# A gated-scan and quantised-FFN kernel on one core: the normalised x is split token by token and transposed by one DMA per tile, and the quantised levels are rounded in one ScalarE pass

## The chip, the cores and the metric

The kernel runs on one core of one Trainium2 chip. The metric is the device time of one execution in microseconds, lower is better. The time before is 1463.12 us, the median of 3 runs (1462.02 to 1464.32).

## The reference

Input x is (2, 8192, 512) in float32. Two layers follow each other, each with a layernorm before and after it and a residual sum:

```python
x = x + layernorm(attn(layernorm(x), W_zf, b_zf, W_hf, ..., W_g, b_g))
x = x + layernorm(ffn(layernorm(x), weight))

# attn: for a fast and a slow half of the 512 channels
z = sigmoid(x @ W_z + b_z);  ht = x @ W_h + b_h
h = scan over time of  h = (1 - z) * h + z * ht
return sigmoid(h @ W_g + b_g) * h

# ffn: 4-bit levels per token, ternary weights
xh = x @ Hadamard(512)
scale = clip(max|xh| per token, 1e-5) / 7
xq = clip(round(xh / scale), -8, 7) * scale
return xq @ ternary(weight).T
```

## The kernel before

The 16384 tokens are 128 **tiles** of 128 tokens by 512 features. Tiles are numbered so that 4 tiles of one sequence (a **chunk** of 512 tokens) alternate with 4 tiles of the other. The kernel is a software pipeline of **slots**: in slot s each engine does one piece of several different tiles, at fixed lags (the constants `TX = 4`, `TT = QV = -11` and so on: tile s+4 is normalised and transposed, tile s-11 is in the quantisation, the Z, H and G products belong to the chunk at s). Everything is written by hand: each engine has one instruction stream in which `slot(s, j)` lays down the pieces in a fixed order, semaphores tie the streams together, slots -5 to 23 are unrolled, then a loop of 8 slots a turn runs up to slot 119 or so, and the rest are unrolled again. From slot 128 on a shorter "ending" order is used. No scheduler moves anything, so an engine that waits at one piece holds up every piece behind it.

To be nearly as exact as float32, an operand of a matmul is kept as two float16 numbers, hi and lo = value - hi, and a product is 12 matmuls ("three": hi*hi, lo*hi, hi*lo over four 128-blocks).

The path of x before the change, for tile k = s+4, is: ScalarE normalises into the SBUF tile `xn` (`norm_x`, L452); TensorE transposes it in four float32 transposes into PSUM bank A (`x_transposed`, at L882); ScalarE copies bank A to float16 `xT_hi` (`x_hi`, L501); VectorE subtracts to make `xT_lo` (`x_lo`, L792), which stands last in its slot. The Z product at the head of a chunk waits for all four of the chunk's tiles.

The path of the levels, for tile k = s-11: VectorE takes the maximum of the Hadamard product (bank K, L741) and inverts it; ScalarE scales and adds a large constant so that the addition rounds (`levels`, L479, tile q_plus_magic); a second ScalarE pass takes the constant off and writes bfloat16 (`levels_16`, L484, tile q); TensorE transposes q (L1023), ScalarE copies it (`qT`, L509), and TensorE multiplies with the ternary weights into bank F.

Other names that the text uses: on ScalarE `state_hi` (h_hi, L522) is the last piece of a slot, `gate_sigmoid` (L445, on bank G) the first of the next, then `norm_x`, then `t_hi` (tT_hi, L459). On VectorE the slot begins with ffn_out (L704), two statistics, `t_lo` (tT_lo, L720), the aggregates (L736), `state_lo` (h_lo, L693) and `levels_max` (absmax, L741), and has the scan (h_scaled, L785) near its end. `hadamard_all` (L428) is set-up work of ScalarE that stands between `state_hi` and `gate_sigmoid` in slots 12 to 15 only.

Of the kernel before, what the change touches and what calls it, by code (L numbers as in the profile page):

```python
# [26 lines left out]
P = 128  # L27
# [9 lines left out]
MAGIC = 1.5 * 2.0 ** 23  # L37
# [17 lines left out]
def sandwich(nc, x, W_zf, b_zf, W_hf, b_hf, W_zs, b_zs, W_hs, b_hs, W_g, b_g, weight, had, out):  # L55
# [57 lines left out]
    with ExitStack() as ctx:  # L113
# [20 lines left out]
        xn = sb("xn", [P, 2, D], F32)  # L134
        xT_hi = sb("xT_hi", [P, 2, NB, D], F16)
        xT_lo = sb("xT_lo", [P, 2, NB, D], F16)
# [13 lines left out]
        q16 = sb("q16", [P, D], BF16)  # L150
# [15 lines left out]
        magic = sb("magic", [P, 2], F32)  # L166
# [26 lines left out]
        sq_z, sq_h, sq_g = (h[:, c, :, :].bitcast(BF16) for h, c in ((h_lo, 0), (h_lo, 1), (h_hi, 1)))  # L193
        ones = u2[:, 0:P]
# [30 lines left out]
        xn_ready, xT_ps, xT_hi_ready, xT_ready = sem("xn_ready"), sem("xT_ps"), sem("xT_hi_ready"), sem("xT_ready")  # L225
# [8 lines left out]
        q_ready = sem("q_ready")  # L234
# [27 lines left out]
        def _(sp):  # L262
            steps = N // BODY
# [5 lines left out]
            def load(step, place, c):  # L269

                if isinstance(step, int):
                    src, dst = x_p[c, step, :, :, :], ring[:, place, c, :, :]
                else:
                    src = x_p[c, bass.ds(step, 1), :, :, :].rearrange("a p i d -> (a p) i d")
                    dst = ring[:, bass.ds(place, 1), c, :, :].rearrange("p a i d -> p (a i) d")
                sp.dma_start(dst, src).then_inc(x_in[c], 16)

            def store(step, place, c):

                for i in range(NB):  # L280
                    sp.wait_ge(out_ready, step * BODY + (c * NB + i + 1))
                    if isinstance(step, int):
                        dst, src = out_p[c, step, i, :, :], ring[:, place, c, i, :]
                    else:
                        dst = out_p[c, bass.ds(step, 1), i, :, :].rearrange("a p d -> (a p) d")
                        src = ring[:, bass.ds(place, 1), c, i, :].rearrange("p a d -> p (a d)")
                    sp.dma_start(dst, src).then_inc(stored[i], 16)
                for i in range(NB):
                    sp.wait_ge(stored[i], step * (16 * B) + 16 * (c + 1))

            for step in range(held):
                for c in range(B):

                    if (step, c) == (0, 1):
                        sp.wait_ge(got_h, 32)
                    if (step, c) == (1, 0):
                        sp.wait_ge(got_g, 16)
                    if step:
                        sp.wait_ge(x_in[c], 16 * step)
                    load(step, step, c)  # L300
            with sp.Fori(0, steps // held - 1) as turn:
                with sp.Fori(0, held) as place:
                    for c in range(B):
                        store(turn * held + place, place, c)
                        sp.wait_ge(x_in[c], (turn * held + place) * 16 + 16 * held)
                        load(turn * held + place + held, place, c)
            for step in range(steps - held, steps):
                for c in range(B):
                    store(step, step % held, c)
# [62 lines left out]
        def _(act):  # L372
# [109 lines left out]
            def levels_16(k):  # L482
                act.wait_ge(qv_ready, k + 1)
                nc.scalar.activation(q16[:, :], qv[:, :], ACT.Identity,  # L484
                                     bias=magic[:, 1:2]).then_inc(q_ready, 1)

# [9 lines left out]
            def x_hi(k, kj):  # L496
                c, i = kj // NB, kj % NB
                act.wait_ge(xT_ps, k + 1)
                if after(k, BODY):
                    act.wait_ge(h_ps, chunk_end(k, kj) - BODY)  # L500
                nc.scalar.activation(xT_hi[:, c, :, i * P:(i + 1) * P],  # L501
                                     (pK if early(k) else pA)[:, :].rearrange("p (b t) -> p b t", b=NB), ACT.Copy)\
                    .then_inc(xT_hi_ready, 1)

            def levels_transposed(k, kj):
# [3 lines left out]
                nc.scalar.activation(qT[:, kj % 2, :], pA16 if late(k) else pT16, ACT.Copy).then_inc(qT_ready, 1)  # L509
# [15 lines left out]
            def slot(s, j):  # L525
                if active(s + Y):
                    gate_sigmoid(s + Y, (j + Y) % BODY)
                if ending(s):
# [6 lines left out]
                    if left(s + QV_END, QV):  # L535
                        levels(s + QV_END, (j + QV_END) % BODY)
                        levels_16(s + QV_END)
# [6 lines left out]
                if active(s + TT):  # L544
                    t_hi(s + TT, (j + TT) % BODY)
                if active(s):
                    z_sigmoid(s, j % NB)
# [4 lines left out]
                if active(s + QV):  # L552
                    levels_16(s + QV)
                if active(s + TN):
                    norm_t(s + TN, s, j)
                if active(s + TX):
                    x_hi(s + TX, (j + TX) % BODY)
# [533 lines left out]
```

## Time and profile before

| | |
|---|---|
| median of 3 runs | 1463.12 us |
| the profiled execution | 1464.9 us, its span 1463.1 us |
| TensorE busy | 1398.0 us (96%) |
| VectorE busy | 1311.0 us (90%) |
| ScalarE busy | 1001.9 us (68%) |
| GpSimd busy | 700.4 us (48%) |
| mean granted TensorE clock | 0.984 of full speed |
| DMA, mean share of the 16 engines | 0.13 in the middle of the run |

The busy time of an engine is the sum of the times in which it had an instruction in work; consecutive instructions overlap a little, so the distance between two starts is shorter than the duration printed. The chain of waits follows the program back from its last instruction, at each step to what released it. The timeline lists instructions in order of time, with the idle time of the engine before each in brackets and what ended it.

### The profile page before, as it was taken

The numbers are of one execution on the slowest core, as the hardware profiler recorded it, in microseconds if no ns is written. First come the engines' busy times: TensorE is split into PE (matmuls) and PEld (weight loads), VectorE is DVE, ScalarE is ACT, GpSimd is POOL, SyncE is SP. The second block draws the span as 40 slices with busy tenths as digits, with TensorE's granted clock in tenths as the row PEclk, the third lists the DMA queues.
The fourth block names the chain that finished last, engine by engine and source line by source line (L and its number), as shares of the span: only waits on it lengthen the run. The fifth ranks groups of instructions, "written<-read, shape, count | busy, mean of one in ns | idle before, by whom it ended". The sixth has DMA issues, their size and how long they took to land.

```text
span 1463.1 us, 29175 instructions
## 1 busy us (share of the span) xinstructions
PE 1398.0 (96%) x8115; PEld 770.0 (53%) x8237; DVE 1311.0 (90%) x3034; ACT 1001.9 (68%) x1566; POOL 700.4 (48%) x1646
## 2 busy tenths in 40 slices
PE   3999999999999999999999999999999999999975
PEld 1455555555555555555555555555555555555432
DVE  5778999999999999999999999999999999998875
ACT  4556777776767677676767767676777767676654
POOL 3224455555545455554545555454555545454433
PEclk8999999999999999999999999999999999999987
DMA  9000011111011111101111110111111010000011
GB/s 323 31 1 1 22 52 59 52 59 52 29 51 57 51 51 58 51 29 51 58 50 51 58 51 31 49 58 50 51 58 51 31 49 29 22 30 23 22 37 50
DMA packets 39053, 72.65 MB, mean 50 GB/s; under 512 B 2716, under 2 KB 5160, under 8 KB 38952
## 3 DMA queue, kind: packets, MB, share of 16 engines
q1 hardware_dynamic: 35328, 67.12, 12.7%
q10 hardware_dynamic: 3624, 4.53, 1.0%
q14 instruction: 80, 0.66, 0.2%
q8 instruction: 21, 0.34, 0.1%
HBM read 38.08 MB, written 33.55 MB: 49 GB/s over the span
## 4 chain that ended last, share of the span: by engine, by line
PE 87%; DVE 5%; issue 4%; ACT 2%; POOL 1%; DMA 1%; ACTq 0%; DVEq 0%; POOLq 0%
PE bankZ L924 22%; PE bankH L924 21%; PE bankG L924 21%; PE bankF L940 6%; PE bankA L882 3%; PE bankY L952 3%; PE bankT L882 3%; PE bankK L995 2%; PE bankT L1023 2%; PE bankK L996 2%; DVE absmax L741 1%; DVE h_scaled L785 1%; DMA q_plus_magic<-in_b_hs 1%; DVE tT_lo L720 1%; PE bankK L991 1%
## 5 line engine op out<-in xcount | busy, mean ns | idle before, releaser
L465 ACT ACTIVATE z<-bankZ,z_bias,z_scale 128x512 f32<-128x512 f32 x128 | 99.5, 777 | 296.4 <-PE bankZ L924 296.3
L339 POOL TENSOR_TENSOR var_eps<-mean_var,eps 128x4 f32<-128x4 f32 (+2 forms) x146 | 70.9, 486 | 462.2 <-DVE mean_var L736 461.9
L924 PE MATMUL bankZ<-xT_hi,wz_hi 128*128 128x512 f16 x512 | 195.6, 382 | 5.1 <-DVE xT_lo L792 5.1
L924 PE MATMUL bankZ<-xT_lo,wz_hi 128*128 128x512 f16 x512 | 195.8, 382 | 0.0
L924 PE MATMUL bankZ<-xT_hi,wz_lo 128*128 128x512 f16 x512 | 195.8, 382 | 0.0
L357 POOL TENSOR_TENSOR butterfly<-tn 128x256 f32<-128x256 f32 x118 | 85.7, 726 | 228.1 <-ACT tn L493 228.1
L924 PE MATMUL bankG<-h_hi,wg_hi 128*128 128x512 f16 x512 | 194.0, 379 | 0.8 <-DVE y L715 0.6
L924 PE MATMUL bankH<-xT_hi,wh_hi 128*128 128x512 f16 x512 | 194.3, 379 | 0.0
L924 PE MATMUL bankH<-xT_lo,wh_hi 128*128 128x512 f16 x512 | 194.2, 379 | 0.0
L924 PE MATMUL bankH<-xT_hi,wh_lo 128*128 128x512 f16 x512 | 194.0, 379 | 0.0
L924 PE MATMUL bankG<-h_hi,wg_lo 128*128 128x512 f16 x512 | 194.0, 379 | 0.0
L924 PE MATMUL bankG<-h_lo,wg_hi 128*128 128x512 f16 x512 | 194.0, 379 | 0.0
L785 DVE TENSOR_TENSOR_SCAN h_scaled<-one_minus_z,h_scaled,bankH 128x512 f32<-128x512 f32 x120 | 151.5, 1263 | 0.1
L704 DVE TENSOR_TENSOR ffn_out<-bankF,w_row 128x512 f32<-128x512 f32 x128 | 88.5, 691 | 66.3 <-PE bankF L940 66.2
L341 POOL TENSOR_TENSOR rsqrt<-var_eps,minus_half 128x4 f32<-128x4 f32 (+2 forms) x146 | 136.5, 935 | 11.4
L522 ACT ACTIVATE h_hi<-h_scaled 128x512 f16<-128x512 f32 x128 | 80.7, 630 | 82.4 <-DVE h_scaled L785 82.0
L940 PE MATMUL bankF<-ternary,qT 128*128 128x512 bf16 x391 | 106.9, 383 | 7.2 <-ACT qT L509 0.7
L493 ACT ACTIVATE tn<-x_ring,minus_mean_rstd,rstd 128x512 f32 (+1 forms) x128 | 103.1, 805 | 12.7 <-POOL minus_mean_rstd L350 12.7
L778 DVE SCALAR_TENSOR_TENSOR bankH<-bankH,h_bias,z 128x512 f32<-128x512 f32 x128 | 96.4, 754 | 14.7 <-PE bankH L924 12.1
L515 ACT ACTIVATE ffn_normed<-ffn_out,minus_mean_rstd,rstd 128x512 f32<-128x512 f32 x128 | 104.5, 817 | 5.8 <-POOL minus_mean_rstd L350 5.8
L452 ACT ACTIVATE xn<-x_ring,minus_mean_rstd,rstd 128x512 f32 (+1 forms) x128 | 102.8, 803 | 7.7 <-POOL minus_mean_rstd L350 7.7
L757 DVE SCALAR_TENSOR_TENSOR x_ring<-bankY,rstd,x_ring 128x512 f32 (+1 forms) x128 | 95.1, 743 | 12.7 <-POOL rstd L343 12.7
(157 smaller groups left out, 3386.5 us busy)
## 6 DMA issues: line engine op xcount, KB each, us to landing
x_ring<-in_x SPq DMA_DIRECT2D x32, 1024.0 KB, 5.3
out_dram<-x_ring SPq DMA_DIRECT2D x128, 256.0 KB, 2.0
raw_g<-in_W_g ACTq DMA_DIRECT2D x1, 1024.0 KB, 10.3
y<-in_weight ACTq DMA_DIRECT2D x1, 1024.0 KB, 5.0
y<-in_W_zf ACTq DMA_DIRECT2D x1, 512.0 KB, 7.1
y<-in_W_zs ACTq DMA_DIRECT2D x1, 512.0 KB, 8.1
y<-in_W_hf ACTq DMA_DIRECT2D x1, 512.0 KB, 9.0
y<-in_W_hs ACTq DMA_DIRECT2D x1, 512.0 KB, 9.9
```

The source lines that it names most:

```text
L341: gp.tensor_tensor(rt[:, cols_], ve[:, cols_], mhalf[:, cols_], ALU.pow).then_inc(pool, 1)
L452: nc.scalar.activation(xn[:, kj % 2, :], x_tile(k), ACT.Identity, bias=nb[:, bj, 0:1], scale=rs[:, bj, 0:1]).then_inc(xn_ready, 1)
L465: nc.scalar.activation(z_sb[:, :], pZ[:, :], ACT.Sigmoid, bias=z_bias[:, 0, b:b + 1], scale=z_scale[:, 0, b:b + 1]).then_inc(z_ready, 1)
L493: nc.scalar.activation(tn[:, :], x_tile(k), ACT.Identity, bias=nb[:, bj, 2:3], scale=rs[:, bj, 2:3]).then_inc(tn_ready, 1)
L515: nc.scalar.activation(fn[:, :], fb[:, :], ACT.Identity, bias=nb[:, bj, 3:4], scale=rs[:, bj, 3:4]).then_inc(fn_ready, 1)
L704: v.tensor_tensor(fb[:, :], pF[:, :], w_row[:, :], ALU.mult).then_inc(f_ready, 1)
L757: v.scalar_tensor_tensor(x_tile(k), pY[:, :], rs[:, bj, 1:2], x_tile(k), ALU.mult, ALU.add).then_inc(t_ready, 1)
L778: v.scalar_tensor_tensor(pH[:, :], pH[:, :], h_bias[:, b:b + 1], z_sb[:, :], ALU.add, ALU.mult).then_inc(zh_ready, 1)
L785: v.tensor_tensor_scan(hs[:, c, b, :], a_sb[:, :], pH[:, :], 0.0 if first else hs[:, c, b, D - 1:D], ALU.mult, ALU.add).then_inc(h_ready, 1)
L882: last = nc.tensor.transpose(ps[:, b * P:(b + 1) * P], src[:, b * P:(b + 1) * P], ident[:, :])
L924: last = nc.tensor.matmul(ps[:, :], *operands[n], start=n == 0, stop=n == 3 * NB - 1)
L940: last = nc.tensor.matmul(pF[:, :], qT[:, p, b * P:(b + 1) * P], tern[:, b, :], start=b == 0, stop=b == NB - 1)
```

## The change

Four things change.

1. ScalarE's `norm_x` writes bank A in PSUM in place of the SBUF tile `xn`. ScalarE's `x_hi` then makes the float16 half of the untransposed tile from it (tile `x_split`), and VectorE's `x_lo` the other half beside it.
2. A DMA transpose issued by SP turns the 128 x 1024 float16 tile (256 KB) into `xT`, eight 128 x 128 blocks. It waits for `x_lo` and for the transpose of the tile before; the Z product waits for its completion. TensorE's four transposes of x are gone.
3. The pieces move: `x_hi` from behind `norm_t` to right behind `t_hi`, and `x_lo` from the end of VectorE's slot to between `state_lo` and `levels_max`.
4. The rounding constant is changed so that the lower half of q_plus_magic is, read as bfloat16, 3 + level/64. TensorE transposes that half directly, and ScalarE's copy to `qT` scales by 64 and takes 192 off. `levels_16` is gone.

SP's stream is unrolled and now holds, per slot, one transpose and one store, and the 1 MB loads every fourth slot. The diff, cut to its core:

```diff
-MAGIC = 1.5 * 2.0 ** 23
+LEVEL_BITS = 0x4040
+LEVEL_STEP = 2.0 ** -6
+MAGIC = 1.5 * 2.0 ** 23 + LEVEL_BITS
...
+        q16 = qv[:, :].bitcast(BF16).rearrange("p (d half) -> p d half", half=2)[:, :, 0]
...
+            def x_transposed(k, kj):
+                c, i = kj // NB, kj % NB
+                sp.wait_ge(xs_ready, k + 1)
+                if after(k, 1):
+                    sp.wait_ge(xT_in, k * 16)
+                if after(k, BODY):
+                    sp.wait_ge(h_ps, chunk_end(k, kj) - BODY)
+                dst = xT[:, c, :, :, i * P:(i + 1) * P].rearrange("p h b t -> p (h b) t")
+                src = xs[:, kj % 2, :, :].rearrange("p h d -> p (h d)")
+                sp.dma_start_transpose(dst, src).then_inc(xT_in, 16)
...
             def norm_x(k, kj, b, bj):
                 stats(b)
-                if after(k, 2):
-                    act.wait_ge(xT_ps, k - 1)
-                nc.scalar.activation(xn[:, kj % 2, :], x_tile(k), ACT.Identity,
+                if isinstance(k, int) and 2 <= k < 5:
+                    act.wait_ge(xs_ready, k - 1)
+                elif after(k, 5):
+                    act.wait_ge(xs_ready, k)
+                nc.scalar.activation((pK if early(k) else pA)[:, :], x_tile(k), ACT.Identity,
...
             def x_hi(k, kj):
+                act.wait_ge(xn_ready, k + 1)
+                if after(k, 2):
+                    act.wait_ge(xT_in, (k - 1) * 16)
+                nc.scalar.activation(xs[:, kj % 2, 0, :], (pK if early(k) else pA)[:, :], ACT.Copy)\
...
             def levels_transposed(k, kj):
-                nc.scalar.activation(qT[:, kj % 2, :], pA16 if late(k) else pT16, ACT.Copy).then_inc(qT_ready, 1)
+                nc.scalar.activation(qT[:, kj % 2, :], pA16 if late(k) else pT16, ACT.Copy, scale=1.0 / LEVEL_STEP,
+                                     bias=-3.0 / LEVEL_STEP).then_inc(qT_ready, 1)
...
             def x_lo(k, kj):
+                ve_.wait_ge(xs_hi_ready, k + 1)
+                v.tensor_tensor(xs[:, kj % 2, 1, :], (pK if early(k) else pA)[:, :], xs[:, kj % 2, 0, :],
+                                ALU.subtract).then_inc(xs_ready, 1)
...
             def z_product(s, j, passes):
-                        pe.wait_ge(xT_ready, chunk_end(s, j))
+                        pe.wait_ge(xT_in, chunk_end(s, j) * 16)
...
-            def x_transposed(s, j):
-                    transposes(pK if early(k) else pA, xn[:, (j + TX) % 2, :], xT_ps)
```

VectorE's stream from `t_lo` to the inverse scale, in a slot of the full pipeline, before (line numbers of the profile):

```order
L720 TENSOR_TENSOR tT_lo<-bankT,tT_hi 128x512
L734 MEMSET carrier 128x1
L736 BN_AGGR mean_var<-bn_stats 128x2 x4
L693 SCALAR_TENSOR_TENSOR h_lo<-h_scaled,h_hi 128x512
L741 TENSOR_REDUCE absmax<-bankK 128x1
L747 TENSOR_SCALAR q_scale<-absmax 128x1
L752 RECIPROCAL q_inverse<-q_scale 128x1
```

and the same place now:

```order
L732 TENSOR_TENSOR tT_lo<-bankT,tT_hi 128x512
L746 MEMSET carrier 128x1
L748 BN_AGGR mean_var<-bn_stats 128x2 x4
L705 SCALAR_TENSOR_TENSOR h_lo<-h_scaled,h_hi 128x512
L803 TENSOR_TENSOR x_split<-bankA,x_split 128x512
L753 TENSOR_REDUCE absmax<-bankK 128x1
L759 TENSOR_SCALAR q_scale<-absmax 128x1
L764 RECIPROCAL q_inverse<-q_scale 128x1
```

`x_lo` (L803, x_split) has moved to a place between `t_lo` and the scan; before, it stood behind the scan.

ScalarE's stream from the end of one slot (h_hi) through the next, before:

```order
L522 ACTIVATE h_hi<-h_scaled 128x512
L445 ACTIVATE bankG<-bankG,raw_biases,inverse_scales 128x512
L452 ACTIVATE xn<-x_ring,minus_mean_rstd,rstd 128x512
L459 ACTIVATE tT_hi<-bankT 128x512
L465 ACTIVATE z<-bankZ,z_bias,z_scale 128x512
L479 ACTIVATE q_plus_magic<-bankK,magic,q_inverse 128x512
L471 ACTIVATE one_minus_z<-bankZ,z_bias,z_scale 128x512
L484 ACTIVATE q<-q_plus_magic,magic 128x512
L493 ACTIVATE tn<-x_ring,minus_mean_rstd,rstd 128x512
L501 ACTIVATE xT_hi<-bankA 128x4x128
L509 ACTIVATE qT<-bankT 128x512
```

and now:

```order
L537 ACTIVATE h_hi<-h_scaled 128x512
L464 ACTIVATE bankG<-bankG,raw_biases,inverse_scales 128x512
L473 ACTIVATE bankA<-x_ring,minus_mean_rstd,rstd 128x512
L480 ACTIVATE tT_hi<-bankT 128x512
L516 ACTIVATE x_split<-bankA 128x512
L486 ACTIVATE z<-bankZ,z_bias,z_scale 128x512
L500 ACTIVATE q_plus_magic<-bankK,magic,q_inverse 128x512
L492 ACTIVATE one_minus_z<-bankZ,z_bias,z_scale 128x512
L509 ACTIVATE tn<-x_ring,minus_mean_rstd,rstd 128x512
L523 ACTIVATE qT<-bankT 128x512
```

The four pieces from h_hi to tT_hi stand as before, with bank A as the target of the third; `x_hi` (L516) has moved up behind them, and the pass that wrote q is gone.

## Rows read from the trace of the kernel before

**Rows 1.** The page: busy us (share of the span) and instructions by engine
```profile
PE 1398.0 (96%) x8115; PEld 770.0 (53%) x8237; DVE 1311.0 (90%) x3034; ACT 1001.9 (68%) x1566; POOL 700.4 (48%) x1646
```

**Rows 2.** Busy us (instructions) by engine in one stretch, granted clock, DMA share, GB/s
```profile
300.00:1300.00 1000.00, 994.58 (x5913) 555.59 (x6006) 935.66 (x2161) 716.57 (x1128) 505.72 (x1127) 1.00 0.13 47
```

**Rows 3.** The chain of waits from 695 to 720 us: start, us, what
```profile
700.12 0.81 PE bankF L940 x3
...
701.81 2.16 PE bankZ L924 x10
...
707.43 0.44 PE bankA L882 x4
...
710.74 0.81 PE bankF L940 x3
```

**Rows 4.** VectorE's timeline from 699 to 711 us: start, duration, instruction
```profile
700.97 0.69 DVE L704 TENSOR_TENSOR ffn_out<-bankF,w_row 128x512 f32<-128x512 f32 x1 [0.46 <-PE bankF L940]
...
702.78 0.68 DVE L720 TENSOR_TENSOR tT_lo<-bankT,tT_hi 128x512 f16<-128x512 f32 x1
```

**Rows 5.** VectorE's timeline from 155 to 180 us (slots 14 and 15)
```profile
160.06 0.69 DVE L720 TENSOR_TENSOR tT_lo<-bankT,tT_hi 128x512 f16<-128x512 f32 x1 [0.39 <-ACT tT_hi L459]
...
160.96 0.66 DVE L693 SCALAR_TENSOR_TENSOR h_lo<-h_scaled,h_hi 128x512 f16<-128x512 f32 x1
161.54 0.68 DVE L741 TENSOR_REDUCE absmax<-bankK 128x1 f32<-128x512 f32 x1
...
166.33 1.26 DVE L785 TENSOR_TENSOR_SCAN h_scaled<-one_minus_z,h_scaled,bankH 128x512 f32<-128x512 f32 x1
...
170.94 0.69 DVE L720 TENSOR_TENSOR tT_lo<-bankT,tT_hi 128x512 f16<-128x512 f32 x1 [0.41 <-ACT tT_hi L459]
```

**Rows 6.** ScalarE's timeline from 155 to 180 us
```profile
167.62 0.63 ACT L522 ACTIVATE h_hi<-h_scaled 128x512 f16<-128x512 f32 x1 [0.55 <-DVE h_scaled L785]
168.16 0.89 ACT L428 ACTIVATE hadamard_all<-hadamard 128x128 f16<-128x128 f16 x4
168.96 0.73 ACT L445 ACTIVATE bankG<-bankG,raw_biases,inverse_scales 128x512 f32<-128x512 f32 x1
169.62 0.80 ACT L452 ACTIVATE xn<-x_ring,minus_mean_rstd,rstd 128x512 f32<-128x512 f32 x1
170.33 0.58 ACT L459 ACTIVATE tT_hi<-bankT 128x512 f16<-128x512 f32 x1
```

**Rows 7.** VectorE's timeline from 764 to 780 us, at a loop turn
```profile
774.12 0.66 DVE L792 TENSOR_TENSOR xT_lo<-bankA,xT_hi 128x512 f16<-128x512 f32 x1
775.80 0.69 DVE L704 TENSOR_TENSOR ffn_out<-bankF,w_row 128x512 f32<-128x512 f32 x1 [1.02 <-PE bankF L940]
```

**Rows 8.** VectorE's timeline from 1335 to 1400 us, slot 127
```profile
1368.81 1.26 DVE L785 TENSOR_TENSOR_SCAN h_scaled<-one_minus_z,h_scaled,bankH 128x512 f32<-128x512 f32 x1
```

**Rows 9.** DMA issues: count, KB each, median us from issue to landing
```profile
x_ring<-in_x SPq DMA_DIRECT2D x32, 1024.0 KB, 5.3
out_dram<-x_ring SPq DMA_DIRECT2D x128, 256.0 KB, 2.0
```

**Rows 10.** The chain of waits in the first 110 us
```profile
33.18 0.70 DVE xT_lo L792
...
34.01 5.28 PE bankZ L924 x12
```

**Rows 11.** The chain of waits in the last 90 us
```profile
1422.52 0.68 DVE absmax L741
...
1425.04 0.73 ACT q L484
...
1429.53 0.70 DVE absmax L741
...
1436.54 0.68 DVE absmax L741
...
1451.37 0.73 ACT q L484
```

More of the change, by code:

```diff
@@ L267, in _ @@
             out_p = out.rearrange("b (m i p) d -> b m i p d", i=NB, p=P)
[L269 to L287, printed above, removed]
+            def load(step, c):
+                sp.dma_start(ring[:, step % held, c, :, :], x_p[c, step, :, :, :]).then_inc(x_in[c], 16)
@@ L288, in store, with all_stored, refill @@
+            def store(k):
+                step, c, i = k // BODY, k % BODY // NB, k % NB
+                sp.wait_ge(out_ready, k + 1)
+                sp.dma_start(out_p[c, step, i, :, :], ring[:, step % held, c, i, :]).then_inc(stored[i], 16)
+            def all_stored(step, c):
                 for i in range(NB):
                     sp.wait_ge(stored[i], step * (16 * B) + 16 * (c + 1))
[L291 to L295, printed above, removed]
+            def refill(step, c):
+                all_stored(step, c)
+                sp.wait_ge(x_in[c], (step + held) * 16)
+                load(step + held, c)
@@ new lines, in slot, with first_loads @@
+            def slot(s):
+                if active(s + TX):
+                    x_transposed(s + TX, (s + TX) % BODY)
+                k = s + (SUM_END if ending(s) else SUM)
+                if left(k, SUM) if ending(s) else active(k):
+                    store(k)
+                    step, c = (k - 1) // BODY, (k - 1) % BODY // NB
+                    if k % NB == 0 and k > 0 and step + held < N // BODY:
+                        refill(step, c)
+            def first_loads(s):
+                if s == FIRST:
+                    load(0, 0)
+                    sp.wait_ge(got_h, 32)
+                    load(0, 1)
+                if s in range(-3, -3 + 4 * (held - 1), 2):
+                    step, c = 1 + (s + 3) // 4, (s + 3) % 4 // 2
@@ L296, in _ @@
                     if (step, c) == (1, 0):
                         sp.wait_ge(got_g, 16)
[L298 to L306, printed above, removed]
@@ L307, in _ @@
-            for step in range(steps - held, steps):
-                for c in range(B):
-                    store(step, step % held, c)
+                    sp.wait_ge(x_in[c], 16 * step)
+                    load(step, c)
+            for s in range(FIRST, LAST + 1):
+                first_loads(s)
+                slot(s)
+            for c in range(B):
+                all_stored(N // BODY - 1, c)
         @block.gpsimd
@@ L480, in levels @@
                                      scale=qi[:, kj:kj + 1]).then_inc(qv_ready, 1)
[L482 to L485, printed above, removed]
             def norm_t(k, b, bj):
@@ L496, in x_hi @@
             def x_hi(k, kj):
[L497 to L503, printed above, removed]
+                act.wait_ge(xn_ready, k + 1)
+                if after(k, 2):
+                    act.wait_ge(xT_in, (k - 1) * 16)
+                nc.scalar.activation(xs[:, kj % 2, 0, :], (pK if early(k) else pA)[:, :], ACT.Copy)\
+                    .then_inc(xs_hi_ready, 1)
             def levels_transposed(k, kj):
@@ L545, in slot @@
                     t_hi(s + TT, (j + TT) % BODY)
+                if active(s + TX):
+                    x_hi(s + TX, (j + TX) % BODY)
                 if active(s):
@@ L835, in slot @@
                     state_lo(s + HL, (j + HL) % BODY)
+                if active(s + TX):
+                    x_lo(s + TX, (j + TX) % BODY)
                 if active(s + QV):
@@ L854, in slot @@
                     scan(s, j // NB, j % NB)
-                if isinstance(s, int) and -3 <= s < 0:
-                    x_lo(s + TX - 1, (j + TX - 1) % BODY)
-                if not isinstance(s, int) or -1 <= s < N - TX:
-                    x_lo(s + TX, (j + TX) % BODY)
             run(ve_, slot, ahead)
```

40 lines of the change are left out of this document (9 added, 31 removed).

## The prediction

> **What bounds the kernel now.** I read the page first: TensorE is busy 96% of the span, VectorE 90% [rows 1]. Over the middle 1000 us TensorE is busy 994.6 us at the full granted clock (2.4 GHz) and VectorE 935.7 [rows 2]. Then the chain of waits of one slot: from one bank F product to the next is 710.74 - 700.12 = 10.62 us (10.61 in its neighbours), with no wait in it, and the four transposes of x are 0.44 us of that [rows 3]. VectorE idles for 0.46 us in front of ffn_out, until TensorE's bank F is ready [rows 4]. So TensorE sets 10.61 us a slot. A reader who stops here gives the change 0.44 us in each of some 112 slots.
>
> The second question is what would set the period if TensorE didn't. The trace answers it in slots 12 to 15, where ScalarE has set-up work (hadamard_all) between two pieces, and where VectorE waits for ScalarE in front of t_lo, 0.39 and 0.41 us [rows 5]. There is a **ring** through two engines. VectorE goes from t_lo (160.06) to the scan (166.33) without a gap: 6.27 us. The scan's end releases h_hi on ScalarE, 167.62 - 166.33 = 1.29. ScalarE then goes in order: h_hi 0.54, hadamard_all 0.80, gate sigmoid 0.66, norm_x 0.71 [rows 6], and t_hi, whose end releases the next t_lo after 170.94 - 170.33 = 0.61 [rows 5, 6]. Sum 10.88, which is exactly the distance of the two t_lo. Without hadamard_all the ring is 10.08 us, half a microsecond under TensorE's 10.61, so it is not seen in the other slots.
>
> **The change part by part.**
>
> *TensorE loses 0.44 us a slot*: its own period becomes 10.17.
>
> *VectorE's x_lo moves into the ring.* Before, it stood behind the scan, beside h_hi and the gate sigmoid on ScalarE, and cost the ring nothing. Now it stands between h_lo and absmax. It keeps its form (PSUM float32 and SBUF float16 in, float16 out) and so its length; it lasts 0.66 [rows 7]; h_lo, as long, lets the next instruction start after 161.54 - 160.96 = 0.58 [rows 5]. I take 0.60. Ring: 10.08 + 0.60 = 10.68.
>
> *norm_x writes PSUM.* In the trace the instruction with PSUM as target (gate sigmoid) takes 0.73 and hands over after 0.66; norm_x with SBUF as target takes 0.80 and 0.71 [rows 6]. Between 0 and 0.05 us is saved; I take 0.04. Ring: 10.64. Bounds: 10.63, and 10.75 if x_lo cannot overlap with its neighbours (0.67) and norm_x gains nothing.
>
> *The other moved pieces.* x_hi now stands behind t_hi on ScalarE, where the engine next waits for the Z product anyway, and x_lo comes 1.48 us after t_lo starts (160.96 - 160.06 and 0.58 [rows 5]) while x_hi ends about 0.5 us after it: no new wait. q_inverse is later by x_lo's 0.60, so q_plus_magic is later, but the pass behind it (levels_16, 0.61) is gone, and TensorE's transposes of the levels still find it ready. All else behind x_lo on VectorE (y, the sums, z times h) has TensorE as its customer, and TensorE now has 10.64 - 10.17 = 0.47 us to spare. These cost nothing; the cover is that 0.47.
>
> *The DMA transpose.* No row shows one. The nearest, a 256 KB store of plain rows, lands in 2.0 us, and a 1 MB load in 5.3 [rows 9]. A transpose has the same 256 KB in shorter pieces, so I take 3 to 5 us. What it may take: x_lo ends at t_lo + 1.48 + 0.67 = t_lo + 2.15. At a chunk's head TensorE's Z product starts 2.16 us before the Hadamard product [rows 3], which follows the next t_lo by 0.72 (its 0.67 and a hand-over): t_lo + 10.64 + 0.72 - 2.16 = t_lo + 9.20. So up to 7.05 us are hidden, and another 0.8 before absmax, which has that much slack behind the Hadamard product, is late. SP's queue: between two transposes stand one wait for a tile's sum and a store; a 1 MB load is issued in the slot after a chunk's head and is done (5.3) before the next transpose. DMA engines are 0.13 busy [rows 2], and will be about 0.25. So nothing in the steady part. The page "DMA: Bandwidth & Descriptors" of the Trainium skill (section "Latency and other measured facts") puts a DMA transpose at 261 GB/s, by which 256 KB move in an estimated 1.0 us and the sum stays; its page "VectorE: DVE Perf Modes" (section "The three transpose paths") gives 1309 ns for one 128 x 128 block, by which eight in a row would be an estimated 10.5 us. No run here shows either yet; the second is a rival below.
>
> *The loop turn.* At each turn VectorE goes from x_lo to ffn_out in 1.68 us [rows 7] where 0.60 is its length: 1.08 us of branching. Today most of it hides behind TensorE; the scans of slots 14 and 127 are (1368.81 - 166.33)/113 = 10.64 us apart [rows 5, 8], 0.03 over 10.61, or 0.25 a turn. In the new slot VectorE waits in front of t_lo for 10.64 less its own 9.86 (6.27 + 0.60 + 1.18 for the scan, whose 1.26 overlap the next by 0.08, + 702.78 - 700.97 = 1.81 for ffn_out and two statistics [rows 4]) = 0.78, which hides all but 0.30. No difference.
>
> *Start.* The first Z product starts at 34.01, right behind the last x_lo (33.18 + 0.70) [rows 10]: it now waits for a DMA, +3 us (2 to 5). Slots 1 to 11 have TensorE as the bound and lose one group of transposes each [rows 3]: 11 x 0.44 = -4.8. Slots 12 to 15 are on the ring already: +0.60 - 0.04 each, +2.2. Sum +0.4.
>
> *Steady part*, slots 16 to 123: 108 x (10.64 - 10.61) = +3.2 (bounds +2.2 and +15).
>
> *End.* The pass that wrote q is on the last chain six times, 0.73 us and a hand-over each; two of the six are shown [rows 11]. If all counted it would be -4.8. But absmax comes every 7.01 us where q is on the chain (1422.52 to 1429.53) and again every 7.01 where it isn't (to 1436.54) [rows 11], so another path of about the same length stands beside it. I take the last one in full and half of the others: -2 (0 to -4.8).
>
> **Sum**: 1464.9 + 0.4 + 3.2 - 2 = 1466.5 for the profiled execution, which is itself 1.8 over the median; so about 1465.
>
> **The rivals.**
>
> *A, the ring takes over from TensorE (0.59)*: 1465, own range 1458 to 1474. The evidence is that the ring is seen to the hundredth in slots 14 and 15.
>
> *B, the 0.44 us arrive (0.08)*: period 10.17, 1463 - 108 x 0.44 - 6.4 = about 1409. It needs the ring to be 0.5 us shorter than its rows add up to, for instance if x_lo's place cost nothing. TensorE's 96% speaks for it, rows 5 and 6 against.
>
> *C, the transpose lands late (0.15)*, slower. Place: the Z product at the head of each chunk, behind SP's transpose. It decides above 7.9 us from x_lo's end to the landing, and each microsecond beyond costs a quarter of one in each slot: 9 us give 108 x 0.27 = +30, about 1495; 10.4 give +68, about 1530. For it: the transpose's pieces are a fraction of a store's 2 KB rows. Against it: 7.9 is four times what the store of the same bytes takes.
>
> *D, the transposes themselves set the period (0.08)*: each waits for the one before, so above 10.6 us the slot is as long as a transpose. At 11.5 us from issue to issue: 108 x 0.9 = +97 and more at the start, 1565 or more. The sentence on eight blocks above leads here.
>
> *E, the ring is longer than its rows (0.10)*: 10.75 to 10.85, because x_lo doesn't overlap its neighbours, or because 16 DMA engines write SBUF while VectorE and ScalarE work: +15 to +26, about 1483.
>
> **How the numbers follow.** A measurement of this kernel tells about 0.2% from no change, 1460.2 to 1466.0. Of A's 0.59 some 0.13 fall below that band (the end gives all of its 4.8), 0.29 in it and 0.17 above. Faster: 0.13 + 0.08 = 0.21. Same: 0.29. Slower: 0.17 + 0.15 + 0.08 + 0.10 = 0.50. The predicted time is A's. The range 1454 to 1510 leaves out B, D and the upper part of C, about 0.2 together.
>
> **What would show it.** In the timeline of a steady slot: VectorE idle in front of t_lo for about 0.8 us, ended by ScalarE's tT_hi, and no idle time in front of ffn_out; TensorE idle about 0.45 us in front of the Hadamard product, ended by tT_lo; t_lo to scan 6.87 us; t_lo to t_lo 10.64. bankA's hand-over to tT_hi 0.66. If instead TensorE's Z product waits for the DMA, it is C or D; if nothing waits on TensorE, B. The transpose's time to landing is the number that I know least; an unseen cost of it on other engines would show as longer durations of instructions that were not changed.

## The result, and the profile after

The changed kernel takes 1487.24 us (median of 4 runs, 1487.0 to 1489.45) against 1463.05 for the kernel before on the same chip. The ratio is 1.0165, 95% interval 1.0152 to 1.0178: slower by 1.65%, little but clear of the noise. The profiled span is 1485.2 us against 1463.1, so the profiles differ by 22.1 us and all of it can be placed.

The page of the changed kernel answers to [rows 1]:

```profile
PE 1379.4 (93%) x7603; PEld 701.6 (47%) x7725; DVE 1305.7 (88%) x3033; ACT 939.1 (63%) x1438; POOL 716.6 (48%) x1646
```

and the stretch from 300 to 1300 us to [rows 2]:

```profile
300.00:1300.00 1000.00, 970.43 (x5446) 497.28 (x5537) 915.79 (x2122) 662.71 (x1017) 513.35 (x1107) 1.00 0.26 71
```

TensorE has 512 instructions less and ScalarE 128 less, as the change says, and every engine but GpSimd is less busy than before. Nothing is full any more: TensorE fell from 994.6 to 970.4 us in this stretch. Three of the four engines got idler and the whole got slower, so the time lies in the engines' waits for one another. Five of the waits over the whole run (engine, line, waited for: us in total, times, longest) tell what changed. Left out are, above all, larger waits of ScalarE and GpSimd, which are busy only 63% and 48%:

```profile
PEld bankK L1002 <- DVE tT_lo L732: 79.0, 112, 1.5
...
DVE tT_lo L732 <- ACT tT_hi L480: 76.6, 101, 1.5
...
DVE x_split L803 <- ACT x_split L516: 21.0, 8, 4.7
...
PE bankZ L931 <- DMA xT<-x_split: 18.7, 2, 15.4
...
DVE ffn_out L716 <- issue: 17.1, 11, 1.7
```

VectorE waits for tT_hi in front of t_lo in nearly every slot, 0.76 us each, and TensorE waits for t_lo in turn. Only at the start does TensorE wait for the DMA, at 42.84 and at 72.56 us. VectorE's timeline from 700 to 722 us shows a loop turn and an ordinary slot; it answers to [rows 4, 5, 7]:

```profile
704.26 1.26 DVE L797 TENSOR_TENSOR_SCAN h_scaled<-one_minus_z,h_scaled,bankH 128x512 f32<-128x512 f32 x1
707.20 0.69 DVE L716 TENSOR_TENSOR ffn_out<-bankF,w_row 128x512 f32<-128x512 f32 x1 [1.68 <-issue]
...
709.00 0.67 DVE L732 TENSOR_TENSOR tT_lo<-bankT,tT_hi 128x512 f16<-128x512 f32 x1
...
710.47 0.68 DVE L803 TENSOR_TENSOR x_split<-bankA,x_split 128x512 f16<-128x512 f32 x1
711.07 0.68 DVE L753 TENSOR_REDUCE absmax<-bankK 128x1 f32<-128x512 f32 x1
...
715.95 1.27 DVE L797 TENSOR_TENSOR_SCAN h_scaled<-one_minus_z,h_scaled,bankH 128x512 f32<-128x512 f32 x1
717.13 0.67 DVE L716 TENSOR_TENSOR ffn_out<-bankF,w_row 128x512 f32<-128x512 f32 x1
...
719.76 0.69 DVE L732 TENSOR_TENSOR tT_lo<-bankT,tT_hi 128x512 f16<-128x512 f32 x1 [0.77 <-ACT tT_hi L480]
```

ScalarE's timeline of the same stretch answers to [rows 6]:

```profile
717.25 0.63 ACT L537 ACTIVATE h_hi<-h_scaled 128x512 f16<-128x512 f32 x1 [1.58 <-DVE h_scaled L797]
717.78 0.73 ACT L464 ACTIVATE bankG<-bankG,raw_biases,inverse_scales 128x512 f32<-128x512 f32 x1
718.45 0.77 ACT L473 ACTIVATE bankA<-x_ring,minus_mean_rstd,rstd 128x512 f32 x1
719.15 0.58 ACT L480 ACTIVATE tT_hi<-bankT 128x512 f16<-128x512 f32 x1
```

The ring can be read off piece by piece: t_lo to scan 715.95 - 709.00 = 6.95; scan to h_hi 1.30; h_hi 0.53; gate sigmoid 0.67; norm_x 0.70; t_hi to t_lo 719.76 - 719.15 = 0.61. Sum 10.76 us, the distance between two t_lo in this first slot after a turn of the loop. In the three slots behind it the distance is 10.79, and in the three before the next turn 10.69 to 10.70, where t_lo to scan takes 6.88.

The DMA transposes (count, us to landing) answer to [rows 9]:

```profile
out_dram<-x_ring SPq DMA_DIRECT2D x128, 256.0 KB, 2.0
xT<-x_split SPq DMA_TRANSPOSE x128, 3.0
```

**Where the 22.1 us are.** The starts of the scans mark the slots in both profiles:

| stretch | before | after | difference | forecast |
|---|---|---|---|---|
| to the scan of slot 0 | 43.17 | 51.77 | +8.6 | +3 |
| slots 0 to 11 | 90.62 | 88.86 | -1.8 | -4.8 |
| slots 11 to 16 | 54.01 | 56.01 | +2.0 | +2.2 |
| slots 16 to 120 (the loop, 8 slots a pass: 12 passes, 11 turns) | 1107.21 | 1125.54 | +18.3 | +3.2 |
| slots 120 to 127 | 73.80 | 71.25 | -2.6 | |
| scan of slot 127 to the end | 94.3 | 91.8 | -2.5 | -2 |

### The profile page after: what moved, and what is told of

Its sections match the earlier page's. It is cut to its first block, busy times and chain, and to the rows that moved or that the text cites. A ratio compares the mean times of both kernels' runs of the same rounds, so it can differ in the third digit from the quotient of the medians.

```text
span 1485.2 us, 27635 instructions
## 1 busy us (share of the span) xinstructions
PE 1379.4 (93%) x7603; PEld 701.6 (47%) x7725; DVE 1305.7 (88%) x3033; ACT 939.1 (63%) x1438; POOL 716.6 (48%) x1646
## 3 DMA queue, kind: packets, MB, share of 16 engines
q1 hardware_dynamic: 170496, 100.69, 24.7%
## 4 chain that ended last, share of the span: by engine, by line
ACT 29%; DVE 23%; issue 20%; POOL 14%; PE 9%; DVEq 1%; ACTq 1%; POOLq 1%; DMA 1%
DVE h_scaled L797 10%; POOL rsqrt L360 6%; ACT ffn_normed L530 6%; ACT bankA L473 5%; ACT tn L509 5%; ACT bankG L464 5%; ACT tT_hi L480 4%; DVE mean_var L748 3%; POOL var_eps L358 3%; ACT qT L523 3%; PE bankH L931 3%; PE bankZ L931 3%; PE bankG L931 2%; ACT one_minus_z L492 2%; DVE absmax L753 1%
## 5 line engine op out<-in xcount | busy, mean ns | idle before, releaser
L931 PE MATMUL bankZ<-xT,wz_hi 128*128 128x512 f16 x1024 | 326.5, 382 | 20.1 <-DMA xT<-x_split 18.7
L931 PE MATMUL bankH<-xT,wh_hi 128*128 128x512 f16 x1024 | 304.7, 379 | 0.0
L376 POOL TENSOR_TENSOR butterfly<-tn 128x256 f32<-128x256 f32 x118 | 104.2, 883 | 203.3 <-ACT tn L509 203.3
L931 PE MATMUL bankZ<-xT,wz_lo 128*128 128x512 f16 x512 | 195.6, 382 | 0.0
L931 PE MATMUL bankH<-xT,wh_lo 128*128 128x512 f16 x512 | 194.0, 379 | 0.0
L931 PEld LDWEIGHTS bankH<-xT,wh_hi 128*128 128x128 f16 x1024 | 100.3, 98 | 121.2 <-issue 0.6
L732 DVE TENSOR_TENSOR tT_lo<-bankT,tT_hi 128x512 f16<-128x512 f32 x128 | 88.1, 688 | 76.7 <-ACT tT_hi L480 76.6
L931 PEld LDWEIGHTS bankZ<-xT,wz_hi 128*128 128x128 f16 x1024 | 100.5, 98 | 102.0 <-issue 20.4
L500 ACT ACTIVATE q_plus_magic<-bankK,magic,q_inverse 128x512 f32<-128x512 f32 x128 | 99.5, 777 | 69.8 <-DVE q_inverse L764 69.8
L360 POOL TENSOR_TENSOR rsqrt<-var_eps,minus_half 128x4 f32<-128x4 f32 (+2 forms) x146 | 136.5, 935 | 11.4
```

Of the source, the lines that this page charges most:

```text
L360: gp.tensor_tensor(rt[:, cols_], ve[:, cols_], mhalf[:, cols_], ALU.pow).then_inc(pool, 1)
L376: gp.tensor_tensor(u1[:, 0:D // 2], lo, hi, ALU.add)
L500: nc.scalar.activation(qv[:, :], pK[:, :], ACT.Identity, bias=magic[:, 0:1], scale=qi[:, kj:kj + 1]).then_inc(qv_ready, 1)
L732: v.tensor_tensor(tT_lo[:, kj % 2, :], pT[:, :], tT_hi[:, kj % 2, :], ALU.subtract)\
L931: last = nc.tensor.matmul(ps[:, :], *operands[n], start=n == 0, stop=n == 3 * NB - 1)
```

## The experiments

The theory: the period is set by the ring t_lo, scan, h_hi, gate sigmoid, norm_x, t_hi, which x_lo's new place lengthened past TensorE's 10.61. Two more costs sit at the start and at the loop turns. The rivals: the DMA transposes land late, or their traffic slows the other engines.

**Taking norm_x out of the ring.**

```diff
+                if active(s + TT):
+                    t_hi(s + TT, (j + TT) % BODY)
                 if isinstance(s, int) and s < 0:
                     norm_x(s + BNX, (j + BNX) % BODY, s, j)
                 elif not isinstance(s, int) or 0 < s < N - XN:
                     norm_x(s + XN, (j + XN) % BODY, s - 1, (j - 1) % BODY)
-                if active(s + TT):
-                    t_hi(s + TT, (j + TT) % BODY)
```

> The changed kernel with one edit on ScalarE: t_hi stands before norm_x in every slot. Ring theory: the period is set by t_lo to scan on VectorE (6.95 in the profile after), 1.30 to h_hi, then h_hi 0.53, gate 0.67, norm_x 0.70, t_hi to t_lo 0.61. Taking norm_x's 0.70 out leaves 10.05, so TensorE's own 10.17 sets the slot: 0.55 less in 108 slots, about -60 us, 1425 us. Rival (the transposes by DMA slow the other engines, or land late): the slot stays at 10.7 or more, 1480 us and above. Rival on the GpSimd side (tn to the butterfly to TensorE's transposes to t_hi is a second ring of about 10 us): between the two, 10.2 to 10.4, 1430 to 1450.

Measured: 1434.04 us, 0.9796 of the kernel before (0.978 to 0.9812). Its chain of waits from 700 to 722 us is all matmuls again, with the bank F products 10.17 and 10.20 us apart:

```profile
700.85 0.81 PE bankF L947 x3
...
711.02 0.81 PE bankF L947 x3
...
721.22 0.81 PE bankF L947 x3
```

Two lines of code changed places, no work was added or removed, all 128 transposes still run by DMA, and the kernel went from 1.65% slower to 2.0% faster than before. The ring theory holds; the transposes neither land late nor slow anything to a degree that shows. The total lies in the band of the rival on the GpSimd side as well, 1430 to 1450, but its slots of 10.2 to 10.4 do not occur: outside the turns they average 10.18, with TensorE at work throughout. At the loop turns a slot still takes 11.4 to 11.8 us. Of the 9 us that are missing to 1425, 7 lie in slots 16 to 120: about 4 because the turns cost more over 10.17 than over 10.69, and 3 because a slot gained 0.52 instead of 0.55.

**x_lo back at the end of the slot.**

```diff
                 if active(s + HL):
                     state_lo(s + HL, (j + HL) % BODY)
-                if active(s + TX):
-                    x_lo(s + TX, (j + TX) % BODY)
...
                 if active(s):
                     scan(s, j // NB, j % NB)
+                if not isinstance(s, int) or -1 <= s < N - TX:
+                    x_lo(s + TX, (j + TX) % BODY)
```

(and in slots -3 to -1 the tile before, as in the kernel before).

> The changed kernel with x_lo back at the end of VectorE's slot, as before the change; the DMA transposes stay. Ring theory: the ring loses 0.60 and TensorE would set the slot, but x_lo now ends about 1.9 us after the scan starts and the transpose lands 3.0 later, so that the Z product at each chunk's head waits 1 to 2 us: 10.5 a slot on average, about 1460 us, with the wait put down to the DMA, once in four slots. The start gets 5 to 6 us back as well: about 1455. Rival (x_lo's place costs nothing, the DMA traffic does): 1485 or more.

Measured: 1525.65 us, 1.0421 (1.0394 to 1.0448). The period in the slots between is 10.17 to 10.20, so the ring is short again, but every fourth slot takes 12.6 to 15.5 us where I had reckoned with 11.5. The total missed by 70 us. TensorE's timeline at a chunk's head:

```profile
641.70 1.03 PE L934 MATMUL bankZ<-xT,wz_hi 128*128 128x512 f16 x2 [2.94 <-DMA xT<-x_split]
```

and its clock around it (busy us of PE, PEld, DVE, ACT, POOL, then the granted clock):

```profile
641.70:645.00 3.30, 3.30 (x9) 1.25 (x10) 0.47 (x1) 0.00 (x0) 2.22 (x6) 0.54 0.00 0
645.00:650.00 5.00, 5.00 (x34) 2.63 (x33) 3.93 (x9) 3.57 (x6) 0.59 (x1) 1.00 0.00 0
```

This transpose is issued at 637.92 and landed 3.74 us later; TensorE waits 2.94, and after that wait its granted clock is at the lower level (1.2 GHz) for most of the next 3.3 us, so that the first matmuls come 0.43 us apart instead of 0.22. The waits at the chunk heads from slot 12 to 120 are 2.3 to 3.5 us long, where I had expected 1 to 2. After 16 of these 28 waits the granted clock over the next 3.3 us was 0.50 to 0.64, and the slot took 14.2 to 15.5 us; after the other 12 it was 1.00, and the slot took 12.6 to 13.4. The length of the wait does not tell which: at 1263.66, after 2.94 us as here, the clock stayed, and at 419.47, after 2.37, it was 0.50. So the waits alone cost 2.4 to 3.2 us a chunk, and with the slow matmuls it is 4.0 to 5.3. x_lo did have to move, then, when the transpose went to the DMA; what was wrong was to put it in the ring without taking something else out.

**One more pass in the kernel before.** No DMA transposes here; the pass writes h_lo's values into a spare tile `fill`.

```diff
                 if active(s + HL):
                     state_lo(s + HL, (j + HL) % BODY)
+                    v.scalar_tensor_tensor(fill[:, :], hs[:, c_, b_, :], HSHIFT, h_hi[:, c_, b_, :],
+                                           ALU.mult, ALU.subtract)
```

> The kernel before, transposes of x on TensorE, plus one more VectorE pass of x_lo's length (a second writing of h_lo's values into a spare tile) at the place to which x_lo was moved. Ring theory: no DMA is needed for the loss; the ring is 10.08 + 0.60 + up to 0.1 = 10.68 to 10.78 against TensorE's 10.61, so +0.07 to +0.17 in 108 slots, 1471 to 1481 us. Rival (the loss is the DMA's): 1463 us, no change.

Measured: 1511.52 us, 1.033 (1.0313 to 1.0347), +48 us where the ring theory had said 8 to 18. The waits from 300 to 1300 us say why:

```profile
PEld bankT L1029 <- ACT q L485: 43.2, 90, 0.8
```

The pass makes q_inverse later, and with the second rounding pass still in place q comes too late for TensorE, which waits in front of its transposes of the levels, 0.48 us each. That is another path than the one to be tested, so the run does not single out the ring. With the next run, where the second rounding pass is gone and 25 us come back, it shows what the one-pass rounding does for the change: it pays for the lateness that x_lo brings.

**The same pass, with the one-pass rounding**, again in the kernel before.

```diff
+                    v.scalar_tensor_tensor(fill[:, :], hs[:, c_, b_, :], HSHIFT, h_hi[:, c_, b_, :],
+                                           ALU.mult, ALU.subtract)
...
-MAGIC = 1.5 * 2.0 ** 23
+MAGIC = 1.5 * 2.0 ** 23 + LEVEL_BITS
...
-                    levels_16(s + QV)
```

> The kernel before with two edits: the one-pass rounding of the change, and one more VectorE pass of x_lo's length at the place where x_lo stands after it. x is still transposed on TensorE, no DMA transposes. Ring theory: with the second rounding pass gone TensorE no longer waits for q, and the ring alone is left: 10.7 to 10.8 a slot against 10.61, and about 11.5 at the loop turns; 1476 to 1485 us, near the changed kernel. Rival (any pass at this place makes TensorE wait for the levels, as in the run of the extra pass alone): 11.0 a slot, 1505 us or more.

Measured: 1486.34 us, 1.015 (1.0133 to 1.0166), the time of the changed kernel, with x transposed on TensorE and not one DMA transpose. The extra pass lasts 0.68 us, as x_lo does. Most slots take 10.70 to 10.91 us, those at the loop turns 11.5 to 11.8, nearly as in the changed kernel. That the totals agree to 1 us is luck: the scan of slot 0 is 9.1 us earlier here, and slots 0 to 11 are 3.9 longer. What compares is the stretch from slot 16 to 120: 1128.7 us here, 1125.5 in the changed kernel, 1107.2 before. The kernel has both costs: TensorE's full work and the lengthened ring, and the ring decides. So the loss in the steady part needs no DMA.

**A plain copy in place of the transpose.**

```diff
-                src = xs[:, kj % 2, :, :].rearrange("p h d -> p (h d)")
-                sp.dma_start_transpose(dst, src).then_inc(xT_in, 16)
+                src = xs[:, kj % 2, :, :].rearrange("p h (b t) -> p (h b) t", b=NB)
+                sp.dma_start(dst, src).then_inc(xT_in, 16)
```

> The changed kernel with each DMA transpose replaced by a plain DMA copy of the same 256 KB between the same tiles; the transposition is left out, so that the output is not the reference's. Ring theory: the transposes are hidden in the steady part, so only their landing before the first product shows: 1 us or less below the changed kernel, 1486 us. Rival (the transposes' many small packets slow the engines' own SBUF accesses): norm_x, the scan and the period get shorter, 10 us or more below.

Measured: 1486.08 us, 1.0154 (1.0137 to 1.0171), 1.2 below the changed kernel; its scan of slot 0 is 1.1 earlier, and the slots in the middle are the same to 0.01 us, those at the turns to 0.3. On its page the copy stands as

```profile
xT<-x_split SPq DMA_DIRECT2D x128, 256.0 KB, 2.9
```

so it lands only 0.1 us before the transpose. The run answers less than it was meant to: the copy moves the same bytes in nearly as many packets (168448 on its queue, 170496 with the transposes, 35328 in the kernel before), so it can show what the transposing costs beside copying, but not what the traffic costs. The traffic is ruled out by the run before it, which has none, and by the durations: between the kernel before and the changed one no unchanged instruction of ScalarE or VectorE differs by more than 0.02 us in the mean. One of GpSimd's four butterfly passes went from 0.73 to 0.90 us, but it does so with the one-pass rounding alone too, without any DMA transpose.

**The one-pass rounding alone**, in the kernel before.

```diff
-MAGIC = 1.5 * 2.0 ** 23
+MAGIC = 1.5 * 2.0 ** 23 + LEVEL_BITS
...
-                    levels_16(s + QV)
...
-                nc.scalar.activation(qT[:, kj % 2, :], pA16 if late(k) else pT16, ACT.Copy).then_inc(qT_ready, 1)
+                nc.scalar.activation(qT[:, kj % 2, :], pA16 if late(k) else pT16, ACT.Copy, scale=1.0 / LEVEL_STEP,
+                                     bias=-3.0 / LEVEL_STEP).then_inc(qT_ready, 1)
```

> The kernel before with one part of the change: the levels rounded in one ScalarE pass. Theory: in the steady part ScalarE is not the bound and nothing moves (10.61 a slot); the last slots lose the pass that wrote q, 2 to 2.5 us: 1461 us. Rival (TensorE reads every second bfloat16 of q_plus_magic as its stationary operand more slowly): 1463 us or more, with longer weight loads.

Measured: 1459.0 us, 0.9971 (0.9962 to 0.9981). The weight loads of TensorE's transposes of the levels take 98 ns in the median, with the strided operand and before. From the scan of slot 127 to the end it is 92.3 us against 94.3, and slots 120 to 127 are 1.2 shorter. This part of the change is a small gain.

**x_lo of the slots before slot 0 at the end of the slot**, in the changed kernel.

```diff
+                if active(s + TX) and after(s, 0):
                     x_lo(s + TX, (j + TX) % BODY)
...
+                if isinstance(s, int) and -3 <= s < 0:
+                    x_lo(s + TX - 1, (j + TX - 1) % BODY)
+                if isinstance(s, int) and s == -1:
+                    x_lo(s + TX, (j + TX) % BODY)
```

> The changed kernel, with x_lo of the three slots before slot 0 put back to the end of the slot, where it stood before the change; from slot 0 on nothing differs. Theory: in those slots x_lo holds up VectorE until ScalarE has the same slot's x, 3.2 us each (9.6 in all), of which 5 to 6 us are on the path to the first Z product. So about 5.5 us less at the first scan and over the whole: 1481 to 1482 us. Rival (the late start is the DMA transpose's landing alone, 3 us a tile in a row): no change, 1487 us.

Measured: 1483.79 us, 1.0137 (1.012 to 1.0154), 3.5 below the changed kernel, where 5.5 was expected; the scan of slot 0 is at 47.49 instead of 51.77. The edit moves x_lo in four slots, -4 to -1, and not in three. In the changed kernel VectorE's timeline from 10 to 44 us had

```profile
14.11 0.69 DVE L803 TENSOR_TENSOR x_split<-bankA,x_split 128x512 f16<-128x512 f32 x1 [4.67 <-ACT x_split L516]
...
23.49 0.69 DVE L803 TENSOR_TENSOR x_split<-bankK,x_split 128x512 f16<-128x512 f32 x1 [3.20 <-ACT x_split L516]
...
32.14 0.69 DVE L803 TENSOR_TENSOR x_split<-bankA,x_split 128x512 f16<-128x512 f32 x1 [3.20 <-ACT x_split L516]
...
38.95 0.69 DVE L803 TENSOR_TENSOR x_split<-bankK,x_split 128x512 f16<-128x512 f32 x1 [3.21 <-ACT x_split L516]
```

In these slots ScalarE normalises and splits only after this slot's aggregates have gone through GpSimd. x_lo, now ahead of the rest of VectorE's slot, stands and waits 4.67 us once and 3.2 us three times, and the weight preparation behind it waits too. Of the other 4.3 us at slot 0 the last transpose is 3.05: in the chain of waits it runs from 39.66, and the first Z product starts at 42.84.

**VectorE's stream without its loop**, in the changed kernel.

```diff
-            run(ve_, slot, ahead)
+            for s in range(FIRST, LAST + 1):
+                if s < LOOP0:
+                    ahead(s)
+                slot(s, s % BODY)
```

> The changed kernel with VectorE's stream written out without its loop; the order of the instructions is the same. Theory: a loop turn costs VectorE 2.9 us from the scan's start to the next ffn_out whatever stands between; x_lo used to lie in that shadow, now it is bare, and the ring shows 0.9 us of it at each of 12 turns. Without the turns the spacing is 10.7 to 10.8 everywhere: 10 to 11 us less, about 1476 us. Rival (the long slot at a turn is TensorE's or ScalarE's own loop turn): no change.

Measured: 1474.75 us, 1.0071 (1.0054 to 1.0088), 12.5 below the changed kernel. The scans are 10.69 apart from slot 16 to 121 with one exception (11.03). The loop costs in two ways: 0.9 us at each of 11 turns, and 0.1 us in the three slots at 10.79 behind each. Why those three are longer was not asked. The turn does not depend on what stands in it: in the run with the extra pass and one-pass rounding x_lo still stands behind the scan, and from the scan's start to ffn_out its turns take 2.7 to 3.0 us, against 2.6 to 2.9 in the changed kernel.

**The three edits together**: t_hi ahead of norm_x, x_lo of the first slots at the end, VectorE without its loop.

```diff
+                    t_hi(s + TT, (j + TT) % BODY)
                 if isinstance(s, int) and s < 0:
                     norm_x(s + BNX, (j + BNX) % BODY, s, j)
...
+                if active(s + TX) and after(s, 0):
                     x_lo(s + TX, (j + TX) % BODY)
...
-            run(ve_, slot, ahead)
+            for s in range(FIRST, LAST + 1):
```

> The changed kernel with three edits together: t_hi ahead of norm_x on ScalarE, x_lo of the slots before slot 0 at the end of the slot, VectorE's stream without its loop. If the three costs are separate they add up: 1434 - 5.5 (start) - 12 turns x 1.2 to 1.4 (the turn's slot was 11.6 against 10.17 with the first edit alone) = 1412 to 1415 us. If the turn's cost is TensorE's own loop turn, the third edit gives nothing: 1428 us.

Measured: 1411.8 us (1409.66 to 1414.6), 0.9649 of the kernel before (0.9633 to 0.9665). From 300 to 1300 us:

```profile
300.00:1300.00 1000.00, 999.94 (x5896) 539.14 (x5895) 964.51 (x2244) 707.69 (x1077) 542.84 (x1180) 1.00 0.27 73
```

TensorE is full, at 10.18 us a slot on average. The costs add up as reckoned.

**The same without DMA transposes**: one-pass rounding, t_hi ahead of norm_x and VectorE without its loop, in the kernel before.

```diff
-                    levels_16(s + QV)
...
+                    t_hi(s + TT, (j + TT) % BODY)
                 if isinstance(s, int) and s < 0:
                     norm_x(s + BNX, (j + BNX) % BODY, s, j)
...
-            run(ve_, slot, ahead)
+            for s in range(FIRST, LAST + 1):
```

> The kernel before with everything but the DMA transposes and the move of x_lo that goes with them: one-pass rounding, t_hi ahead of norm_x, VectorE's stream without its loop. Theory: TensorE is the bound at 10.61 a slot whatever ScalarE and VectorE do, so only the end (-2.5) and a part of the loop turns (-0 to -4) are won: 1457 to 1461 us. The difference to the best kernel with DMA transposes, about 47 us, is then what the transposes cost TensorE: 0.44 in 108 slots. Rival (the order on ScalarE is worth its 30 to 50 us by itself): 1430 us or less.

Measured: 1455.67 us, 0.9957 (0.9941 to 0.9974). TensorE is full here too:

```profile
300.00:1300.00 1000.00, 1000.00 (x6029) 560.82 (x6027) 936.15 (x2165) 677.25 (x1038) 520.11 (x1133) 1.00 0.13 47
```

The order on ScalarE, even with VectorE's loop gone, is worth next to nothing while TensorE has the transposes to do (3.3 us, 1459.0 - 1455.67), and the transposes by DMA, with the moves that go with them, are worth less than nothing while the ring is long (-28 us, 1459.0 - 1487.24). Once order and loop are changed, the same transposes are worth 44 us (1455.67 - 1411.8): 0.43 us a slot.

## Why the prediction was right or wrong

**What bounds, before and after: right.** The forecast named the ring from slots 14 and 15 of the kernel before, and that TensorE's 0.44 us would not arrive. The waits of the profile after and the run with norm_x out of the ring show both. The forecast signs were: VectorE idle about 0.8 us in front of t_lo (0.77), none in front of ffn_out outside the turns, TensorE waiting in front of the Hadamard product (0.71 us on average, turns included, for the forecast 0.45): all there. The sum t_lo to scan was forecast at 6.87 and is 6.87 in slots 16 to 21.

**The size: too small.** The likeliest case said 1465 with its own range to 1474; it came out at 1487, inside the whole range of 1454 to 1510, on the side that had a chance of one half. That the range holds it is in part luck: its upper part was there for rivals C and E, and neither of their causes occurred; it was the likeliest case that came, 13 us above its own range. Three terms were mis-sized.

*The loop turn, the largest.* The step said that a turn adds 1.08 us to VectorE's own length and that the wait in front of t_lo would hide all but 0.30. The 1.08 was measured from x_lo's start [rows 7] and x_lo's 0.60 counted as work. But from the scan's start to ffn_out it was 775.80 - 772.94 = 2.86 us before, with x_lo within it:

```profile
772.94 1.26 DVE L785 TENSOR_TENSOR_SCAN h_scaled<-one_minus_z,h_scaled,bankH 128x512 f32<-128x512 f32 x1
```

Now it is 707.20 - 704.26 = 2.94, with nothing within it. (The row of ffn_out there [rows 7] names bank F, but TensorE's bank F matmuls run from 774.41 for 0.81 us, so they were done 0.6 us earlier.) The 11 turns take 2.7 to 3.0 us before and 2.6 to 2.9 now, whatever stands there; x_lo lay in their shadow. So the turn adds 2.94 - 1.18 = 1.76 us to what VectorE now has in the ring's way, and not 1.08. Of these 2.94 the ring hides only what lies before t_lo is due: t_lo comes 4.74 after the scan instead of 3.81, 0.93 a turn instead of 0.30. In addition three of the eight slots are at 10.79 instead of 10.69, which the run without the loop removes. Together 1.14 us in each 8 slots (86.66 on average, against 8 x 10.69), 13.7 us over 12 passes. The forecast had 0.30 a turn, 3.6 us.

*The ring itself.* Forecast 10.64, measured without the loop's part 10.69. x_lo cost its 0.60 (710.47 to 711.07). Most of the missing 0.05 is norm_x: with PSUM as target it lasts 0.77 instead of 0.80, but hands over after 0.70 (0.71 before), where I had taken 0.67 by the gate sigmoid. That one reads PSUM too, while norm_x reads SBUF, and it is another function; which of the two makes it shorter no run shows. The Trainium skill's page "ScalarE: Activation LUTs" (section "Step-by-step: what each stage is for") calls PSUM the lower-latency target for an activation; the trace agrees for the duration (0.03 us shorter) and shows next to nothing of it in the hand-over (0.01). Over 104 slots 10.69 instead of 10.64 is 5 us.

*The start.* Forecast +3 for the first product, measured +8.8 (42.84 for 34.01), and +8.6 at the scan of slot 0. The transpose's landing was right (3.05). The step looked at which pieces stand behind x_lo only in the full pipeline, not in the slots before slot 0, where x_hi is late by design and the old code had x_lo one tile behind. The prediction had listed the queue behind x_lo, and left out these slots. Putting x_lo back there gave 4.3 us at slot 0 and 3.5 over the whole. Slots 0 to 11 gained 1.8 instead of 4.8. The profiles place most of the rest, though no run was made for it. From slot 5 to 10 each slot gains 0.43 to 0.53, as forecast. But slot 0 to 1 is 1.1 longer (7.08 for 5.95), because VectorE idles in front of x_lo once more and goes from there to the next scan without a gap:

```profile
56.78 0.69 DVE L803 TENSOR_TENSOR x_split<-bankA,x_split 128x512 f16<-128x512 f32 x1 [2.41 <-ACT x_split L516]
```

Slot 10 to 11 is 0.4 longer (10.00 for 9.59): VectorE idles 1.44 us in front of t_lo there, so the ring decides already, and with norm_x out of it the same slot takes 9.31.

**The DMA transpose: right.** 3.0 us to landing, in the range of 3 to 5, and TensorE waited for one only twice, both times at the start; the plain copy gives the same time but for 1.2 us. Of the two pages of the Trainium skill that were weighed, the one with 261 GB/s ("DMA: Bandwidth & Descriptors", section "Latency and other measured facts") can be true here: it gave an estimated 1.0 us of movement for 256 KB, and the 3.0 us have room for that. No run separates the movement from the rest. The transpose lands 1.0 us later than the store to DRAM, but the plain copy between the same tiles does so by 0.9, so that difference is hardly the transposing. The Trainium skill's 1309 ns for one block ("VectorE: DVE Perf Modes", section "The three transpose paths"), taken eight times in a row, is not what happens: the eight blocks land within 3.0.

**The end: right**, -2.5 for -2; the one-pass rounding alone gives 2.0 of it. From slot 121 to 127 the slots take 9.9 to 10.2 instead of 10.2 to 10.6, another -2.6 that the forecast did not have. From slot 124 on no x is left to prepare, so norm_x and x_lo are out of the ring; why slots 122 and 123 are short already was not asked.

**The rivals.** B (the 0.44 us arrive) was wrong for this kernel. Its period of 10.17 comes out when norm_x leaves the ring (1434.04 us); its total of 1409 is reached, nearly, only with the loop and the first slots mended as well (1411.8), which B did not reckon with. C's place is what the run with x_lo at the end shows, at a higher price than 0.25 a microsecond, since TensorE's clock falls after half of the waits. E (a ring longer than its rows) is nearest in time, but its causes are not there: x_lo overlaps its neighbour as forecast (0.60), the slots outside the loop are at 10.69 and not at 10.75 or more, and the run with the extra pass has the same steady slots without a DMA transpose.

## What to carry to other kernels

When one engine is 96% busy, ask for the second bound before relieving it: add up the ring of waits through the other engines, in a stretch where something else already pushed the first engine aside. A piece that is moved to feed a transfer earlier is paid for at the place it is put, and what has to leave that place may be a piece on another engine. Look at the loop turn and the fill slots separately, and measure a turn from the last instruction before its gap that will still be there after the change.

## What the runs showed of the hardware

- A DMA transpose of 128 x 1024 float16 values (256 KB) between SBUF tiles lands 3.0 us after its issue in the median (128 of them, 3.0 to 6.6), a plain copy between the same tiles in 2.9, a plain copy of as many bytes to DRAM in 2.0. One each 10.2 to 10.8 us changes the mean duration of no instruction of ScalarE or VectorE by more than 0.02 us.
- A loop turn on VectorE: 2.6 to 3.0 us from the start of the scan to ffn_out, over 11 turns in each of three kernels, of which 1.18 are the scan's own and, where x_lo stands behind it, 0.60 more are x_lo's.
- After idle times of TensorE of 2.3 to 3.5 us, in the run with x_lo at the end, the granted clock over the next 3.3 us was 0.50 to 0.64 in 16 cases and 1.00 in 12; waits of 2.4 and of 2.9 us are on both sides.
- Reading every second bfloat16 of a float32 tile as the operand of TensorE's weight load: 98 ns a load in the median, as from a dense tile.
